# Layernorm's inverse root by ScalarE's square root instead of VectorE's iteration, with normalising and projections placed anew

## The diff under test

VectorE now stops at the variance; ScalarE takes its square root (a new function, layer_norm), and VectorE forms the reciprocal and refines it once. For the three batches that open feed-forward 1 and experts 1, ScalarE does this inside the last pair of heads, ahead of its unit 3. In feed-forward 1 ScalarE normalises batches 1 and 2, and later batch 3, where VectorE normalised all four. Attention 1's first six projections run in pair 30, units 10 to 15, as attention 0's already do, and no longer behind the last pair. The max in the grid step is written with one tensor input.

```diff
@@ -39,8 +39,6 @@
     DIGITS = 15
     BLOCK = 32
     QUANTUM = 0.125
-    ROOT_SEED = 1597463007.0
-    ROOT_PART = 0.375 ** 2
     MAGIC = 1.5 * 2.0 ** 23 * QUANTUM
 
     ctx = ExitStack()
@@ -173,7 +171,7 @@
         xd = dram("row_sums", [T * P, D], fp32)
 
 
-        G = sems("all", "weights", "chain", "out", "wq_t", "gp", "bq", "bias", "scales", "shared", "scaled", "over", "rounded",
+        G = sems("all", "weights", "chain", "out", "wq_t", "gp", "bq", "variances", "roots", "bias", "scales", "shared", "scaled", "over", "rounded",
                  "score", "score_rows", "exp_in", "exp_out", "probs", "sel", "prefix", "banks",
                  "digits", "tokens", "one_i", "one_k", "at_cell", "held", "at_slot", "index", "rows_out", "x_out", "parts0", "consts", "m_pad", x_in=B)
         FQ = [sems(f"ffn{n}", "ready", "t_full", "t_free", "y_full", "y_free") for n in range(2)]
@@ -209,6 +207,7 @@
 
         EARLY = T // 4 - T // (4 * B)
         PROJECT_AT = [(PAIRS - 2, u) for u in range(10, UNITS_A)]
+        ROOTS_AT = (PAIRS - 1, 3)
 
         def projected(y):
 
@@ -576,6 +575,13 @@
 
         @block.scalar
         def _(act):
+            roots = [0]
+
+            def layer_norm(tiles=(0, T)):
+                act.wait_ge(G["variances"], roots[0] + 1)
+                nc.scalar.activation(stat[:, 3, slice(*tiles)], stat[:, 2, slice(*tiles)], ACT.Sqrt).then_inc(G["roots"], 1)
+                roots[0] += 1
+
             shared = [0]
 
             def normalise(groups):
@@ -591,8 +597,12 @@
             def ffn(n, k):
                 S = FQ[n]
                 if n == 0:
-                    normalise(range(1, B))
+                    layer_norm()
+                normalise(range(1, B - n))
                 for g in range(T // 4 + (n == 0)):
+                    if n and g == T // 8:
+                        layer_norm(((B - 1) * TB, T))
+                        normalise([B - 1])
 
                     act.wait_ge(S["t_full"], g + 1)
                     first = n == 0 and g == 0
@@ -664,6 +675,8 @@
                         if u == 2 * LAG - 1 and not (first and s == 0):
                             q = s - 1
                             evacuate(4 * it + q, q % 2, None if first and q < 2 else 2 * it + q // 2)
+                        if (p, u) == ROOTS_AT:
+                            layer_norm((0, (B - 1) * TB))
                         if u == TURN and has_t:
                             act.wait_ge(S["c_full"], place(p, TURNED) + 1)
                             q = s - 1
@@ -689,7 +702,11 @@
 
             def moe(n, k):
                 S = ME[n]
+                if n == 0:
+                    layer_norm()
                 for g in range(T // 4):
+                    if n and g == EARLY:
+                        layer_norm(((B - 1) * TB, T))
                     act.wait_ge(S["t_full"], g + 1)
                     nc.scalar.activation(xT[:, g * 512:(g + 1) * 512], bank(g % 2), ACT.Copy).then_inc(S["t_free"], 1)
                 for r in range(2):
@@ -791,7 +808,7 @@
                     if g < T // 8:
                         pe.wait_ge(S["ready"], g + 1)
                     elif g < T // 4:
-                        pe.wait_ge(G["shared"], B - 1 + a * T // 8 + g - T // 8 + 1)
+                        pe.wait_ge(G["shared"], B - 1 + a * (B - 1 + T // 8) + g - T // 8 + 1)
                     if g < T // 4:
                         turn(S, g, range(4 * g, 4 * g + 4))
                     if g == 0:
@@ -889,7 +906,7 @@
                             if u % 2 == 0:
                                 pe.wait_ge(S["c_free"], place(p - 1, fill_of(2 * (kt + TB - LAG) + 1, 1)) + 1)
                             with_v((s + 3) % 4, kt + TB - LAG, (0, 1) if u == 2 * LAG - 2 else (u % 2,))
-                        if a == 0 and (p, u) in PROJECT_AT:
+                        if (p, u) in PROJECT_AT:
                             project(a, [PROJECT_AT.index((p, u))])
 
 
@@ -914,8 +931,6 @@
                 for kt in range(TB - LAG, TB):
                     pe.wait_ge(S["c_free"], place(PAIRS - 1, fill_of(2 * kt + 1, 1, False)) + 1)
                     with_v(3, kt)
-                if a:
-                    project(a, range(EARLY))
 
             def moe(n, k):
                 S = ME[n]
@@ -1096,7 +1113,6 @@
                 return last
 
             def means_and_scales(tiles=(0, T), share=False, twice=False):
-
 
 
                 at = slice(*tiles)
@@ -1110,16 +1126,17 @@
                 link(nc.vector.scalar_tensor_tensor(stat[:, 4, at], stat[:, 5, at], D / 4.0, stat[:, 4, at],
                                                     ALU.mult, ALU.add))
                 by, more = ((1.0 + EPS) / D, EPS * EPS) if twice else (1.0 / D, EPS)
-                var, y, w = (stat[:, k, at] for k in (2, 3, 4))
-                link(nc.vector.tensor_scalar(var, w, by, more, ALU.mult, ALU.add))
-                link(nc.vector.tensor_scalar(y.bitcast(i32), var.bitcast(i32), -0.5, ROOT_SEED, ALU.mult, ALU.add))
-
-                for part in (1.0, ROOT_PART):
-                    link(nc.vector.scalar_tensor_tensor(w, y, part, y, ALU.mult, ALU.mult))
-                    link(nc.vector.tensor_tensor(w, w, var, ALU.mult))
-                    link(nc.vector.scalar_tensor_tensor(w, w, -10.0 / 3.0, w, ALU.add, ALU.mult))
-                    link(nc.vector.scalar_tensor_tensor(y, w, 5.0, y, ALU.add, ALU.mult))
-                link(nc.vector.tensor_scalar(SCALE[:, at], y, ROOT_PART, None, ALU.mult))
+                nc.vector.tensor_scalar(stat[:, 2, at], stat[:, 4, at], by, more, ALU.mult, ALU.add
+                                        ).then_inc(G["variances"], 1)
+                roots[0] += 1
+                dve.wait_ge(G["variances"], roots[0])
+                dve.wait_ge(G["roots"], roots[0])
+                link(nc.vector.reciprocal(stat[:, 4, at], stat[:, 3, at]))
+
+                link(nc.vector.tensor_tensor(stat[:, 5, at], stat[:, 4, at], stat[:, 4, at], ALU.mult))
+                link(nc.vector.tensor_tensor(stat[:, 5, at], stat[:, 5, at], stat[:, 2, at], ALU.mult))
+                link(nc.vector.tensor_scalar(stat[:, 5, at], stat[:, 5, at], -0.5, 1.5, ALU.mult, ALU.add))
+                link(nc.vector.tensor_tensor(SCALE[:, at], stat[:, 4, at], stat[:, 5, at], ALU.mult))
                 if share:
 
                     nc.vector.scalar_tensor_tensor(stat[:, 5, at], MEAN[:, at], -1.0, SCALE[:, at], ALU.mult, ALU.mult
@@ -1160,7 +1177,7 @@
                 dve.wait_ge(G["over"], overs[0])
 
                 link(nc.vector.tensor_scalar(e.bitcast(i32), v.bitcast(i32), 0x7F800000, None, ALU.bitwise_and))
-                link(nc.vector.scalar_tensor_tensor(e, e, 1.0, e, ALU.max, ALU.max))
+                link(nc.vector.tensor_scalar(e, e, 1.0, None, ALU.max))
 
                 link(nc.vector.scalar_tensor_tensor(v, e, -2.0 ** -23, v, ALU.mult, ALU.add))
 
@@ -1190,10 +1207,10 @@
                     to_grid(T, 1)
                 def join(y, xs):
                     return nc.vector.scalar_tensor_tensor(xs, bank(2 + y % 6), 0.5, xs, ALU.mult, ALU.add)
-                means_and_scales((0, (B - n) * TB), share=n == 0)
+                means_and_scales((0, (B - n) * TB), share=True)
                 for b in range(B + 1):
                     if b < B:
-                        normalised(b, B if n else 1)
+                        normalised(b, 1)
                         scales(b * TB, TB)
                     if b:
                         to_grid((b - 1) * TB, TB)
@@ -1201,7 +1218,7 @@
                         invert(0, B - 1)
                     if n and b == B - 2:
                         last_batch(0)
-                        means_and_scales(((B - 1) * TB, T))
+                        means_and_scales(((B - 1) * TB, T), share=True)
                     if n and b == B - 1:
                         add_up(S, join, end=T // 8)
                 add_up(S, join, first=n * T // 8)
```

## The computation

```python
def _layernorm(x, axis=-1, eps=1e-05):
    m = jnp.mean(x, axis=axis, keepdims=True)
    v = jnp.var(x, axis=axis, keepdims=True)
    return (x - m) / jnp.sqrt(v + eps)
...
    # L0_ffn: rows and weights in blocks of 32, divided by a scale (block max / 7.5),
    # rounded to the 6-bit grid e2m3, times the scale, then out = xd @ wd.T + bias
    # attn: 16 heads of 8, softmax(q k^T / sqrt(8)) v, output projection
    # L1_ffn: 8 experts, each takes its top 256 tokens of a batch, gelu MLP, scatter-add
    x = L0_attn_x                                     # (4, 1024, 128) fp32
    x = x + 0.5 * _L0_ffn_ref(_layernorm(x), ...)
    x = x + _L0_attn_ref(_layernorm(x), ...)          # has a layernorm with gamma and beta of its own
    x = x + 0.5 * _L0_ffn_ref(_layernorm(x), ...)
    x = x + 0.5 * _L1_ffn_ref(_layernorm(x), ...)
    x = x + _L1_attn_ref(_layernorm(x), ...)
    x = x + 0.5 * _L1_ffn_ref(_layernorm(x), ...)
    return x
```

## The kernel as it stood

| | |
|---|---|
| times of three runs | 2036.03, 2030.41, 2036.56 us |
| profiled execution, its span | 2036.03 us, 2034.3 us |
| granted TensorE clock, mean | 0.909 of full speed |
| busy share: TensorE, VectorE, ScalarE, GpSimd | 86%, 83%, 64%, 18% |
| chain that ended last: VectorE, TensorE | 67%, 26% |
| ScalarE table loads | 5, of 1.28 us each |
| variance to scale on VectorE (L1114 at 725.11 to L1122's end at 727.45) | 10 instructions after the variance, about 0.22 us apart |
| end of the last maximum to start of the last evacuation (L651) | attention 0: 705.50 to 741.46, 36.0 us; attention 1: 1708.21 to 1736.16, 28.0 us |

### One profiled run, no edit

How to read it: one execution, slowest core, us unless ns; L and a number is a source line. 1 busy time by engine, 2 the same in 40 slices (tenths; PEclk the granted TensorE clock), 3 DMA queues, 4 the chain that set the end, 5 groups by cost and what they waited for, 6 DMA issues and landing times.

```text
span 2034.3 us, 41182 instructions
## 1 busy us (share of the span) xinstructions
PE 1740.3 (86%) x16469; PEld 697.6 (34%) x16469; DVE 1685.8 (83%) x2507; ACT 1305.3 (64%) x2425; POOL 360.2 (18%) x511
## 2 busy tenths in 40 slices
PE   1779999999999964449995899999999999635998
PEld 1412222222222223338873122222222222324886
DVE  8899999999999977754438999999999996574443
ACT  2429999999999940102215399999999999201221
POOL 5110000000000011037642000000000000004763
PEclk9859999999999986669998699999999999756999
DMA  2115211111111000314432151111111110211443
GB/s 54 51 53 184 71 41 52 47 35 53 51 40 45 29 29 0 86 26 102 92 78 83 47 202 41 40 47 46 41 62 40 34 61 10 72 40 37 96 93 72
DMA packets 116255, 121.15 MB, mean 60 GB/s; under 512 B 21221, under 2 KB 77157, under 8 KB 116072
## 3 DMA queue, kind: packets, MB, share of 16 engines
q1 hardware_dynamic: 102760, 105.50, 16.4%
q0 software_dynamic: 13312, 13.12, 4.1%
HBM read 63.53 MB, written 45.88 MB: 54 GB/s over the span
## 4 chain that ended last, share of the span: by engine, by line
DVE 67%; PE 26%; issue 2%; ACT 2%; POOL 1%; DMA 1%; SPq 0%; DVEq 0%; POOLq 0%; ACTq 0%
DVE mx L1274 53%; PE ps L1018 6%; PE ps L1029 6%; PE ps L1043 4%; PE ps L842 3%; PE ps L826 2%; PE ps L949 2%; DVE bn L1095 1%; PE ps L832 1%; DVE hn L1132 1%; DVE r L1163 1%; DVE r L1401 1%; PE ps L782 1%; PE ps L1007 1%; DVE r L1353 1%
## 5 line engine op out<-in xcount | busy, mean ns | idle before, releaser
L1274 DVE TENSOR_REDUCE mx<-ps 128x1 f32<-128x1024 f32 x1024 | 1165.9, 1212 | 6.7 <-PE ps L826 6.4
L676 ACT ACTIVATE r<-ps 128x512 f32<-128x512 f32 x2048 | 1098.1, 597 | 43.5 <-PE ps L832 28.6
L826 PE MATMUL ps<-kl,ql 48*128 48x512 bf16 x2048 | 640.4, 395 | 35.1 <-DVE ps L1269 13.2
L832 PE MATMUL ps<-ql,kl 51*128 51x512 bf16 x2048 | 638.4, 385 | 1.4 <-ACT r L676 1.3
L842 PE MATMUL ps<-r 128*16 128x256 f32 x8192 | 629.6, 385 | 0.0
L704 ACT ACTIVATE r<-ps 128x1024 f32<-128x1024 f32 x64 | 65.5, 1024 | 385.0 <-PE ps L1018 385.0
L826 PEld LDWEIGHTS ps<-kl,ql 48*128 48x128 bf16 x2048 | 114.3, 94 | 477.5 <-DVE mx L1274 400.1
L842 PEld LDWEIGHTS ps<-r 128*16 128x16 f32 x8192 | 141.5, 94 | 391.6 <-issue 192.6
L388 POOL CAST mp<-mx 128x16 bf16<-128x16 f32 x64 | 13.4, 209 | 1113.9 <-ACT r L676 1032.8
L339 POOL DMA_INDIRECT r<-token_rows,r x128 | 125.1, 977 | 172.6 <-DVE r L1410 134.2
L832 PEld LDWEIGHTS ps<-ql,kl 51*128 51x128 bf16 x2048 | 127.1, 94 | 59.0 <-ACT r L676 57.5
(11 more groups left out here) (154 smaller groups left out, 1217.3 us busy)
## 6 DMA issues: line engine op xcount, KB each, us to landing
r<-in_w_dram SPq DMA_DIRECT2D x64, 256.0 KB
ql<-q_parts SPq DMA_DIRECT2D x128, 96.0 KB
kl<-k_parts SPq DMA_DIRECT2D x128, 96.0 KB
r<-r SPq DMA_DIRECT2D x64, 128.0 KB
contexts<-r SPq DMA_DIRECT2D x256, 32.0 KB
q_parts<-r SPq DMA_DIRECT2D x8, 768.0 KB, 3.5
k_parts<-r SPq DMA_DIRECT2D x8, 768.0 KB, 5.8
q_parts<-r SPq DMA_DIRECT2D x8, 512.0 KB, 4.5
```

The source lines that it names most:

```text
L676: nc.scalar.activation(exps_of(kt, i)[:, h * HALF:(h + 1) * HALF], ring_bank(c), ACT.Exp).then_inc(S["c_free"], 1)
L826: return nc.tensor.matmul(bank(2 * (u % 2) + h), QL[rows_of, slot, qt * P:(qt + 1) * P], KL[rows_of, slot, h * HALF:(h + 1) * HALF], start ...
L832: nc.tensor.matmul(ring_bank(c), KL[rows_of, slot, kt * P:(kt + 1) * P], QL[rows_of, slot, h * HALF:(h + 1) * HALF], start=True, stop=True ...
L1274: nc.vector.tensor_reduce(mx[:, par, i * TB + qt:i * TB + qt + 1], bank(2 * (u % 2), 2), AX, ALU.max, negate=True).then_inc(S["a_free"], 1)
```

## Measured

Change in run time: +0.99%.

The changed kernel takes 2053.79 us (median of four runs, 2050.87 to 2055.11) against 2033.22 us for the kernel before (four runs): a ratio of 1.0099, 95% interval 1.0075 to 1.0122. It is slower by about 20 us, outside the forecast range. The profiled executions have spans of 2048.3 and 2034.3 us. They lie 14.0 us apart where the medians lie 20.6 apart: the profiled execution of the changed kernel took 2050.09 us, less than each of the four timed ones, and that of the kernel before (2036.03 us) was one of its longer ones.

What follows compares the result with a forecast made beforehand. The prediction took VectorE's reductions to set the pace in the long score loops and summed stages outside them: -4 + 4.5 - 2, about -1.5 us, likeliest 2035.5 us allowing for undercounted serial hand-overs, range 2028 to 2043 us.

Steps and rivals of the forecast that it cites:

- the price of the root: End of attention 0: two table loads of 1.28 us plus the root on ScalarE move the last evacuation by 2.8 us.
- The table loads: On ScalarE between exponentials at the end of attention 0: two loads of 1.28 us each, around the square root.
- The strongest way to the other side: Root in pair 31 waits for statistics as well as tables in both attentions, giving about 2044 us; slower had chance 0.22.
- The cheaper arithmetic: On VectorE: about 0.55 us off each of eight maxima, about 0.45 off each root chain; roughly -4 us in all.
- The normalising behind ScalarE's last evacuation: End of attention 0: ScalarE normalises batch 1 at 0.39 us a tile, ready near 748; stage total with pause +4.5 us.
- Attention 1's projections, moved into the loop (pair 30),: Attention 1: loop stretches by 8.0 us, 18.8 us leave the path; inverse near 1754.7 instead of 1756.35, so -1.7 us.
- the sum of the small terms: Over all stages: -4 + 4.5 - 2, so about -1.5 us.

## Review

### Why the prediction was wrong

**The main cause.** The square root inside the last pair of each attention stops the exponentials for 2.84 us, so TensorE pauses for 3.63 us; its granted clock falls from 1.00 (2.4 GHz) to 0.50 (1.2 GHz) and stays there for the rest of the pair, although TensorE is busy 22.00 of 22.00 us. A unit then takes 1.95 us instead of 1.07, and 13 units are left: 13 x 0.88 is 11.4 us (the rows from the first exponential behind the pause to the last evacuation give 26.6 us against 15.4, which is 11.2), with the pause 14.2, and the stretch from the last maximum to the last evacuation measures 14.2 more in attention 0 (36.0 to 50.2) and 14.7 more in attention 1, beyond the 8.0 that the moved projections account for (28.0 to 50.7). A root of a constant that nothing reads, put there in the kernel before, made it 1.34% slower; taking the roots behind the last pair instead, with everything else as changed, took the time from 1.0099 to 0.9993 of the kernel before.

**The step that failed** is the price of the root: the prediction moved the last evacuation "by 2.8" us, two table loads and the root. The stop of ScalarE did last 2.8 us, but the last evacuation moved by 14.2 us in attention 0 and by 14.7 in attention 1, beyond the 8.0 of the projections. The step took for granted that TensorE would resume at its old pace. In the last pair of the kernel before ScalarE sets the pace at 1.07 us a unit and TensorE is busy 13.33 of 14.00 us at full clock: there is nothing to spare, and at half the clock TensorE is the slower one. The Trainium skill, TensorE: Matmul & The Clock Gate, Part 1, says that the array's default is the throttled state and that activity releases it. The fall behind a pause agrees with it; that steady work would release it again the trace does not show here, as 22 us of busy matmuls ran at 1.2 GHz, and the measurement decides.

The trace of the kernel before held a warning. While the loop of attention 0 opened, TensorE worked with hardly a break at a granted clock of 0.50, and the clock came up to 1.00 only at about 155.5 us, some 5 us after the two score products and the product with the values had begun to run in every unit (windows as above: length, busy us of each engine, clock):

```profile
125.00:135.00 10.00, 8.78 (x18) 1.03 (x16) 10.00 (x10) 0.00 (x0) 0.00 (x0) 0.50 0.00 0
150.00:153.00 3.00, 3.00 (x22) 0.43 (x20) 2.27 (x3) 2.13 (x4) 0.00 (x0) 0.50 0.00 0
156.00:160.00 4.00, 4.00 (x47) 0.94 (x40) 4.00 (x4) 3.98 (x8) 0.83 (x4) 1.00 0.00 0
```

So the low clock under near-constant work could be read from this loop ahead of the change, and the forecast priced all that follows the root at the full clock.

**The table loads** cost what was forecast, and no more than their own time: load, root and load run from 721.65 to 724.49 without a gap between them. The Trainium skill, ScalarE: Activation LUTs, section What ACT_TABLE_LOAD costs, gives 1283 ns for a load, as the trace does, and a drain of about 1.4 us beside it, which by its figures would make two switches about 5.3 us, an estimate from that page; the trace shows 2.84 us with the root. That the load is not what slows TensorE was shown by plain copies of 2.73 us in its place: the last stretch took 50.5 us and the clock was 0.50 again.

**The strongest way to the other side** was named as the root waiting for the statistics in both attentions. It was not that: in attention 0 the variance was ready at 720.75 and ScalarE came to its table load at 721.67, in attention 1 at 1736.87 and 1737.79, so it did not wait. The direction was given a chance of 0.22 for a reason that did not occur.

**The cheaper arithmetic** was right. The one-input max saved 0.53 us an instruction against 0.55 forecast; the first maximum of attention 0 came 3.4 us earlier. With the old root but the new max it came 2.2 earlier, so two root chains gave about 1.2 us, 0.6 each, against the 0.45 that the prediction took off per chain.

**The normalising behind ScalarE's last evacuation** was right in kind: with the root back on VectorE, and so at full clock, VectorE still waits 13.57 us for it. Its price there was 2.6 us to the end of feed-forward 1. The forecast of 4.5 us was for this and a pause of 2.8 us together, so what it left for the normalising, about 1.7, was near; both figures have the cheaper max of this stage in them.

**Attention 1's projections, moved into the loop (pair 30),** were forecast rightly: the last stretch grew by 8.0 us, as read from attention 0, and yet the last contexts came 4.6 us earlier when this was done alone, since VectorE no longer had 18.8 us of statistics and normalising ahead of the inverse. The kernel before with only this took 0.9976 of its time (0.9966 to 0.9985). The prediction had 1.7 us left behind a 2.8 us pause, which is 4.5 without it.

**Together:** with VectorE's root and all the rest of the change the kernel takes 2028.59 us, 0.9978 of the kernel before. So the sum of the small terms had the right sign; it is no larger than what the projections give alone (0.9976). The roots inside the last pairs turned it into a loss of 20 us. In attention 1 the last evacuation came 31.6 us late, and 12.6 of these were given back by the last contexts, as VectorE was no longer late for its inverse there: before, it reached the inverse 20 us behind the last evacuation, after, 7.8 us behind.

### What to carry to other kernels

In a loop where one engine sets the pace and TensorE has little to spare, price a stop of that engine twice: once for its length, and once for every unit left in the loop at half of TensorE's clock. Here the second was four times the first. Look in the trace for stretches of the same loop at the low clock, and take the lengths of the matmuls from them. Put such a stop behind the loop, even if what waits for it starts 16 us later, or keep the operation on an engine that TensorE does not wait for. And when a change bundles several moves, time them apart: one of these was a gain by itself.

### What the runs showed of the hardware

A gap of 1.78 us in TensorE's work, in a loop where its granted clock had been 1.00, was followed by a fall to 0.50 (two copies of ScalarE, 1.07 us, in attention 1's last pair). The fall did not come in the gap but 1.8 us after TensorE had resumed; from then on a unit took 1.95 us. This was seen in one profiled execution. At 0.50 the clock did not rise again within the pair, in any of the three kernels that paused there, with TensorE busy for some 17 to 22 us without a gap; behind gaps of 0.86 us on ScalarE's side this looks like an engine short of work, and it is the clock. What ScalarE did in the pause made next to no difference: 2.73 us of copies and 2.84 us of root and table loads gave 50.5 and 50.2 us. How the clock would have gone with the pause at other places of the loop was not tried.
